# Routed experts of a two-layer language-model tower: gate and up with weights as the stationary side, features on partitions, and VectorE copying a block's weights

## The chip, the cores and the metric

One Trainium2 chip, one of its cores; the whole tower is one program. The metric is device microseconds of that core from the program's first to its last instruction with what the runtime lays around it; lower is better.

## What is computed

4096 tokens (4 sequences of 1024) of 192 features pass an embedding, an attention with softmax, a first mixture of experts (layer 0), a linear attention and a second mixture (layer 1). The part that the change touches is the routed experts of both layers:

```python
# layer 0: the best of 8 experts for each token, 512 hidden features
oe = jax.nn.silu(xe @ w1[e]) * (xe @ w2[e]) @ w3[e]
# layer 1: the best 2 of 8 for each token, 384 hidden features, and a shared expert for all tokens
out = jax.nn.silu(xf @ wg.T) * (xf @ wu.T) @ wd.T
```

All of it is float32 on the chip. A float32 matmul of the program is executed as two passes, each with a weight load (LDWEIGHTS) and a matmul record of its own; a transpose is one pass.

## The kernel before

`route` sorts the tokens by expert into blocks of 128 slots, so that each block has one expert; empty slots point at a spare row. `experts(layer)` then goes over the blocks in pairs: u = 0 and 1 are the two blocks of a pair, k counts the pairs, 20 in layer 0 and 36 in layer 1. F is the number of hidden features, FC = F/128 is 4 in layer 0 and 3 in layer 1. The five engines run loops of their own and meet through semaphores that count pairs or blocks. All experts' weights lie in SBUF: `up_a` holds 128 of the 192 rows of gate and up, `up_b` the other 64 rows of both, `down` the third matrix.

**TensorE**, a pair (`step`, L1695's loop), in this order:

- `full_rows` (L1646): gate and up of both blocks over 128 rows. The transposed tokens `xt` are the stationary side and the expert's weights move, 4 matmuls F columns wide; the result has tokens on partitions. The weights' address depends on the block's expert and is read from a register.
- `transpose_x` (L1628): the next pair's tokens, gathered in `x`, 4 transposes.
- `transpose_g` (L1653): the product `g` of this pair, 2 x FC transposes, since the down projection needs features on partitions.
- `half_rows` (L1639): the next pair's gate and up over the other 64 rows; the two matmuls of a block use the upper and the lower 64 rows of the array. Its weights are `w_b`, a copy that GpSimd makes for each block.
- `down_project` (L1662): 2 x FC matmuls of 192 columns into one PSUM bank.

**ScalarE** takes silu of gate (L1496) and copies the transposed tokens out of PSUM (L1490). **VectorE** multiplies silu by up (`product`, L1521), copies the transposed product out of PSUM (`copy_g`, L1528), and takes the result of a pair into `y` with the two blocks' row numbers in `to_rows` (`take_y`, L1536 and L1537).

**GpSimd** (POOL) issues the indirect DMAs and copies `w_b`. One turn of its loop is `fetch(k, k - 3)` and `scatter_y(k - 2, 0)`: copy the pair's token numbers (L1405), gather block 0's tokens (L1399), scatter block 1 of an older pair (L1430), copy `w_b` of block 0 (L1394), gather block 1, copy `w_b` of block 1, scatter block 0 of a pair. `fetch(k)` begins when TensorE has transposed pair k - 1; the copies wait for `half_rows(k - 1)`. Two blocks may add to neighbouring or spare rows, so every scatter waits until the one before it has landed in `y_rows`:

```python
                if u == 0:
                    pool.wait_ge(y_done, START + 2 * (k + 1))
                    if not isinstance(k, int) or k > 0:
                        pool.wait_ge(y_scattered[1], 16 * k)
                else:
                    pool.wait_ge(y_scattered[0], 16 * (k + 1))
```

After layer 0's last scatter the linear attention loads `y_rows` (L1824). In layer 1 TensorE goes on with the shared expert (L1014 to L1017 and L1029) while VectorE mixes the rows that come back.

Of the kernel before, what the change touches and what calls it, by code (L numbers as in the profile page):

```python
# [24 lines left out]
P = 128  # L25
D = 192
# [11 lines left out]
E = 8  # L38
# [1307 lines left out]
def experts(nc, a, s, layer, k_top, x_tokens, y_rows, out):  # L1346
# [4 lines left out]
    with ExitStack() as ctx:  # L1351
        new_sem = s.semaphores

        def sb(name, shape, dt=F32):
# [17 lines left out]
        (x_ps, xt_done, half_done, gate_ps, silu_done, up_ps, g_done, g_ps, g_t_done, y_ps, y_done,  # L1372
         w_b_done, tokens_taken) = (new_sem(f"ex{layer}_{n}") for n in (
             "x_ps", "xt", "half", "gate_ps", "silu", "up_ps", "g", "g_ps", "g_t", "y_ps", "y", "w_b", "tokens_taken"))
# [12 lines left out]
        PS_X, PS_GATE, PS_UP, PS_G, PS_Y = 0, 1, 3, 5, 7  # L1387

        @block.gpsimd
        def _(pool):  # L1390
# [30 lines left out]
            def scatter_y(k, u):  # L1421

                if u == 0:
                    pool.wait_ge(y_done, START + 2 * (k + 1))
                    if not isinstance(k, int) or k > 0:
                        pool.wait_ge(y_scattered[1], 16 * k)
                else:
# [11 lines left out]
            fetch(2)  # L1439
            scatter_y(0, 0)  # L1440
# [74 lines left out]
        def _(dve):  # L1515
            def product(k, u):
# [3 lines left out]
                dve.wait_ge(g_ps, START + 2 * k)  # L1520
# [9 lines left out]
            def take_y(k):  # L1530

                dve.wait_ge(y_ps, START + k + 1)
                if not isinstance(k, int) or k > 0:
                    for u in range(2):
                        dve.wait_ge(y_scattered[u], 16 * k)
                nc.vector.tensor_copy(to_rows[:], s.slot_rows[:, bass.ds(2 * k, 2)]).then_inc(y_done, 1)  # L1536
                nc.vector.tensor_copy(y[:].rearrange("p u d -> p (u d)"), ps[:, PS_Y, 0:2 * D]).then_inc(y_done, 1)  # L1537

            def step(k):
                product(k, 0)  # L1540
                product(k, 1)
                copy_g(k, 0)
                copy_g(k, 1)
# [33 lines left out]
            step(0)  # L1577
            take_y(0)
            step(1)
            with dve.Fori(2, PAIRS) as k:  # L1580
                take_y(k - 1)
                step(k)
            take_y(PAIRS - 1)
# [17 lines left out]
        def _(pe):  # L1601
# [8 lines left out]
            class Weights:  # L1610
# [4 lines left out]
                def up(self, u, which):  # L1615
                    return up_a[:, which, bass.ds(self.e[u], 1), :].rearrange("p o f -> p (o f)")

# [14 lines left out]
            def half_rows(k):  # L1632

                pe.wait_ge(xt_done, START + k + 1)
                pe.wait_ge(g_done, START + 2 * k)
# [7 lines left out]
            def full_rows(k, w):  # L1643
                for v, bank, done in ((0, PS_GATE, gate_ps), (1, PS_UP, up_ps)):
                    for u in range(2):
                        nc.tensor.matmul(ps[:, bank + u, 0:F], xt[:, u, v, :], w.up(u, v), start=False, stop=True  # L1646
                                         ).then_inc(done, 1)

            def transpose_g(k):
                for u in range(2):  # L1650
                    pe.wait_ge(g_done, START + 2 * k + u + 1)
                    for c in range(FC):
                        last = nc.tensor.transpose(ps[:, PS_G + u, c * P:(c + 1) * P], g[:, u, c * P:(c + 1) * P],  # L1653
                                                   s.ident[:])
                    last.then_inc(g_ps, 1)

            def down_project(k, w):
                pe.wait_ge(y_done, START + 2 * k)
                for u in range(2):
                    pe.wait_ge(g_t_done, START + 2 * k + u + 1)  # L1660
# [945 lines left out]
```

## Time and profile before

| | |
|---|---|
| median of 3 runs | 1745.13 us (1743.96 to 1750.24) |
| profiled execution, span | 1743.6 us, 28478 instructions |
| profiled execution, its own time | 1743.6 us: the profile tells its span alone, and the lowest run of the three is 0.4 us above that |
| busy share of the span | PE 89%, PEld 47%, DVE 62%, ACT 37%, POOL 25% |
| layer 0, first to last gate and up stage | 814.74 to 999.30 us |
| layer 1, first to last gate and up stage | 1416.90 to 1689.34 us |

PE is TensorE's matmuls, PEld its weight loads, which run beside them; DVE is VectorE, ACT ScalarE, POOL GpSimd, SP the engine that issues plain DMAs. Times in the views count from the first instruction of the span. In a timeline a row is a group of like instructions that follow each other: start, time from its first start to its last end, engine, line, operation, tiles out<-in, count, and in brackets how long the engine was idle before it and what ended that. Neighbouring matmul rows overlap by their drains, so a stage's length is taken from its start to the start of the next.

### The profile page before, as it was taken

To read this page: it belongs to the slowest core of one execution; us is meant where nothing else is said; L and a number is where in the kernel's file an instruction comes from. 1 tells how busy PE (TensorE), PEld (TensorE's weight loads), DVE (VectorE), ACT (ScalarE), POOL (GpSimd) and SP (SyncE) were. 2 spreads that over 40 slices of the span, in tenths; PEclk is the share of its full clock that TensorE was granted. 3 is DMA by queue.
4 is the path that set the end of the run, shared out by engine and by line. 5 is a ranking of instruction groups with operands and counts; after the bars stand their busy time and mean duration, and the time that the engine had idled before them with its cause. 6 is when DMAs were issued, how large, how long until landed. Compare 5 with 4: busy or idle time off the path is not lost. (4 is left out here: it accounts for less than half of the span.)

```text
span 1743.6 us, 28478 instructions
## 1 busy us (share of the span) xinstructions
PE 1547.9 (89%) x8868; PEld 811.2 (47%) x8869; DVE 1072.4 (62%) x2326; ACT 640.4 (37%) x947; POOL 436.7 (25%) x521
## 2 busy tenths in 40 slices
PE   4879999999999998675999947999989699999997
PEld 2421222222222221673666624676865356666654
DVE  5978998999899980464333355745524733333336
ACT  3412777776777778212111111121123312122111
POOL 6661000000000000102555442000000236666640
PEclk9865999999999999776999968998989789999999
DMA  2550111011011100811111121000003201111116
GB/s 80 166 156 8 32 37 36 22 35 35 27 37 36 37 1 6 240 46 45 41 41 41 36 73 31 10 11 10 20 10 100 82 25 52 52 52 52 50 39 222
DMA packets 67224, 92.82 MB, mean 53 GB/s; under 512 B 12246, under 2 KB 52377, under 8 KB 66121
## 3 DMA queue, kind: packets, MB, share of 16 engines
q1 hardware_dynamic: 54856, 66.67, 13.3%
q0 software_dynamic: 12288, 25.18, 5.0%
q8 instruction: 40, 0.66, 0.2%
q14 instruction: 40, 0.32, 0.1%
HBM read 61.82 MB, written 29.98 MB: 53 GB/s over the span
## 5 line engine op out<-in xcount | busy, mean ns | idle before, releaser
L585 DVE TENSOR_REDUCE sa_half_max<-psum 128x1 f32<-128x512 f32 x768 | 490.5, 685 | 34.8 <-PE psum L690 29.1
L642 ACT ACTIVATE sa_probs<-psum 128x1024 f32<-128x1024 f32 x384 | 371.9, 1022 | 136.5 <-PE psum L680 135.3
L680 PE MATMUL psum<-q_stack,k_stack 97*128 97x512 bf16 (+1 forms) x768 | 205.7, 387 | 7.7 <-ACT sa_probs L642 6.3
L713 PE MATMUL psum<-sa_probs,sa_v_ext 128*32 128x512 f32 x1536 | 207.1, 612 | 0.6 <-ACT sa_probs L642 0.6
L690 PE MATMUL psum<-k_stack,q_stack 64*128 64x512 bf16 x768 | 183.6, 413 | 9.2 <-PEq L185 8.5
L1646 PE MATMUL psum<-w_e_up_a,ex_xt 128*128 x448 | 172.1, 527 | 0.0
L690 PEld LDWEIGHTS psum<-k_stack,q_stack 64*128 64x128 bf16 x768 | 41.3, 93 | 269.9 <-DVE sa_half_max L585 154.7
L1496 ACT ACTIVATE ex_silu<-psum 128x384 f32<-128x384 f32 (+1 forms) x112 | 59.3, 529 | 289.9 <-PE psum L1646 287.1
L1536 DVE COPY ex_to_rows<-slot_rows 128x2 uint32 (+1 forms) x56 | 12.3, 219 | 214.9 <-DMA y_rows<-ex_y,ex_to_rows 122.2
L1662 PE MATMUL psum<-w_e_down,ex_g_t 128*128 x752 | 137.2, 334 | 0.5 <-DVE ex_g_t L1528 0.5
L1662 PEld LDWEIGHTS psum<-w_e_down,ex_g_t 128*128 128x128 f32 x752 | 120.7, 190 | 34.5 <-issue 34.5
L1430 POOL DMA_INDIRECT y_rows<-ex_y,ex_to_rows x112 | 110.8, 989 | 101.7 <-DVE ex_y L1537 73.5
L1399 POOL DMA_INDIRECT ex_x<-x_tokens,ex_tokens x112 | 110.7, 988 | 54.8 <-POOL ex_tokens L1405 35.5
L1521 DVE TENSOR_TENSOR ex_g<-ex_silu,psum 128x384 f32<-128x384 f32 (+1 forms) x112 | 67.1, 602 | 89.9 <-PE psum L1646 78.4
L574 POOL COPY sa_v_ext<-v_nat 128x512 f32 x12 | 7.3, 614 | 429.8 <-PE psum L713 429.5
L1646 PEld LDWEIGHTS psum<-w_e_up_a,ex_xt 128*128 128x128 f32 x448 | 84.2, 192 | 60.4 <-issue 32.2
L680 PEld LDWEIGHTS psum<-q_stack,k_stack 97*128 97x128 bf16 (+1 forms) x768 | 60.7, 98 | 106.7 <-ACT sa_probs L642 52.0
L1639 PE MATMUL psum<-ex_w_b,ex_xt 64*128 64x384 f32 (+1 forms) x448 | 98.2, 557 | 3.5 <-ACT ex_xt L1490 2.6
L1153 POOL TENSOR_TENSOR sh_work<-sh_work 128x512 f32<-128x512 f32 x6 | 11.1, 1855 | 315.2 <-ACT sh_work L1213 304.4
L1528 DVE COPY ex_g_t<-psum 128x384 f32<-128x384 f32 (+1 forms) x112 | 63.7, 604 | 15.9 <-PE psum L1653 13.4
L1490 ACT COPY ex_xt<-psum 128x512 f32<-128x512 f32 x56 | 32.8, 586 | 100.0 <-PE psum L1628 100.0
L1394 POOL COPY ex_w_b<-w_e_up_b 128x384 f32 (+1 forms) x112 | 61.7, 551 | 14.0 <-PE psum L1639 7.3
(294 smaller groups left out, 2121.7 us busy)
## 6 DMA issues: line engine op xcount, KB each, us to landing
q_stack<-qk_parts SPq DMA_DIRECT2D x144, 64.0 KB, 2.1
k_stack<-qk_parts SPq DMA_DIRECT2D x144, 64.0 KB, 2.1
attn<-y_rows SPq DMA_DIRECT2D x24, 384.0 KB, 4.5
qk_parts<-qk_split SPq DMA_DIRECT2D x16, 384.0 KB, 3.0
x_tokens<-x SPq DMA_DIRECT2D x16, 384.0 KB, 2.6
qk_parts<-qk_split SPq DMA_DIRECT2D x16, 192.0 KB, 4.1
w_e_down<-e_down SPq DMA_DIRECT2D x1, 3072.0 KB, 32.9
out<-h SPq DMA_DIRECT2D x8, 384.0 KB, 4.4
```

The costliest lines, as they stand in the source:

```text
L585: nc.vector.tensor_reduce(half_max[:, g, hd, qt, half:half + 1], slot, AX.X, ALU.max).then_inc(ring_free[r], 1)
L642: nc.scalar.activation(probs[:, st % 2, 2 * pair:2 * pair + 2, :], ps[:, 2 * pair:2 * pair + 2, :], ACT.Exp, scale=SCALE0).then_inc(exp_do ...
L680: last = nc.tensor.matmul(ps[:, hd, :], kst[rows, g, hd, kt * P:(kt + 1) * P], qst[rows, g, hd, half * HALF:(half + 1) * HALF], start=True ...
L690: last = nc.tensor.matmul(ps[:, 4 + r, :], qst[rows, g, hd, qt * P:(qt + 1) * P], kst[rows, g, hd, half * 512:(half + 1) * 512], start=Tru ...
L713: last = nc.tensor.matmul(ps[hd * W:(hd + 1) * W, OUT, :], v_ext[:, g, kt, hd, :], probs[:, st % 2, hd, :], start=(kt == 0), stop=(kt == T ...
L1399: pool.indirect_dma_start(out=x[:, u, :], out_offset=None, in_=x_tokens, in_offset=bass.IndirectOffsetOnAxis(ap=tokens[:, u:u + 1], axis=0 ...
L1430: pool.indirect_dma_start(out=y_rows, out_offset=bass.IndirectOffsetOnAxis(ap=to_rows[:, u:u + 1], axis=0), in_=y[:, u, :], in_offset=None ...
L1521: nc.vector.tensor_tensor(g[:, u, :], silu[:, u, :], ps[:, PS_UP + u, 0:F], ALU.mult).then_inc(g_done, 1)
L1528: nc.vector.tensor_copy(g_t[:, u, :], ps[:, PS_G + u, 0:F]).then_inc(g_t_done, 1)
L1639: last = nc.tensor.matmul(ps[:, bank + u, 0:F], xt[rows_of, u, v, :], w_b[rows_of, u, :], start=True, stop=False)
L1646: nc.tensor.matmul(ps[:, bank + u, 0:F], xt[:, u, v, :], w.up(u, v), start=False, stop=True).then_inc(done, 1)
L1662: last = nc.tensor.matmul(ps[:, PS_Y, u * D:(u + 1) * D], g_t[:, u, c * P:(c + 1) * P], w.down(u, c), start=(c == 0), stop=(c == FC - 1))
```

## The change

Gate and up now have the weights as the stationary side and the transposed tokens as the moving side, in chunks of 128 features, so that the result has features on partitions and the product needs no transposes: `transpose_g`, `copy_g` and `g_t` are gone. `full_rows` takes its weights from `w_a`, a copy of the block's 128 x 2 x F weights that VectorE makes from `up_a`. `down_project` runs for one block at a time, into a PSUM bank of its own, block 0 ahead of `half_rows` and block 1 behind it; `take_y` runs per block. GpSimd's turn is put in another order, and it scatters both blocks of pair k - 2 in the turn of pair k.

```diff
+        w_a = sb("w_a", [P, 2, 2, F])
-        g_t = sb("g_t", [P, 2, F])
...
@@ gpsimd
                 take_tokens(k)
                 gather_x(k, 0)
+                gather_x(k, 1)
+                if scattered is not None:
+                    scatter_y(scattered, 0)
+                pool.wait_ge(half_done, START + k)
+                own_weights(k, 0)
+                own_weights(k, 1)
                 if scattered is not None:
                     scatter_y(scattered, 1)
-                pool.wait_ge(half_done, START + k)
-                own_weights(k, 0)
-                gather_x(k, 1)
-                own_weights(k, 1)
...
+                pool.wait_ge(y_done, y_taken(k, u))
+                if u == 1:
                     pool.wait_ge(y_scattered[0], 16 * (k + 1))
+                elif not isinstance(k, int) or k > 0:
+                    pool.wait_ge(y_scattered[1], 16 * k)
...
-            with pool.Fori(3, PAIRS) as k:
-                fetch(k, k - 3)
-                scatter_y(k - 2, 0)
-            scatter_y(PAIRS - 3, 1)
+            with pool.Fori(2, PAIRS) as k:
+                fetch(k, k - 2)
@@ vector
-            def copy_g(k, u):
-                dve.wait_ge(g_ps, START + 2 * k + u + 1)
-
-                dve.wait_ge(y_ps, START + k)
-                nc.vector.tensor_copy(g_t[:, u, :], ps[:, PS_G + u, 0:F]).then_inc(g_t_done, 1)
...
+            def take_y(k, u):
+
+                dve.wait_ge(y_ps, START + 2 * k + u + 1)
                 if not isinstance(k, int) or k > 0:
+                    dve.wait_ge(y_scattered[u], 16 * k)
+                nc.vector.tensor_copy(to_rows[:, u:u + 1], s.slot_rows[:, bass.ds(2 * k + u, 1)]).then_inc(y_done, 1)
+                nc.vector.tensor_copy(y[:, u, :], ps[:, PS_Y + u, 0:D]).then_inc(y_done, 1)
+
+            def full_weights(k, u):
+
+                e = dve.value_load(s.owner[0:1, bass.ds(2 * k + u, 1)], min_val=0, max_val=E - 1)
+                if not isinstance(k, int) or k > 0:
+                    dve.wait_ge(up_ps, START + 2 * (k - 1) + u + 1)
+                nc.vector.tensor_copy(w_a[:, u], up_a[:, :, bass.ds(e, 1), :].rearrange("p w o f -> p w (o f)")
+                                      ).then_inc(w_a_done, 1)
+
+            def step(k, following):
+                for u in range(2):
+                    product(k, u)
+                    if following:
+                        full_weights(k + 1, u)
+                for u in range(2):
+                    take_y(k, u)
@@ tensor
             def half_rows(k):
...
                 for u in range(2):
-                    for bank, v, rows_of in ((PS_GATE, 1, HIGH), (PS_UP, 0, LOW)):
-                        last = nc.tensor.matmul(ps[:, bank + u, 0:F], xt[rows_of, u, v, :], w_b[rows_of, u, :],
-                                                start=True, stop=False)
+                    if not isinstance(k, int) or k > 0:
+                        pe.wait_ge(g_done, START + 2 * (k - 1) + u + 1)
+                    for c in range(FC):
+                        cols = slice(c * P, (c + 1) * P)
+                        for bank, v, rows_of in ((PS_GATE, 1, HIGH), (PS_UP, 0, LOW)):
+                            last = nc.tensor.matmul(ps[:, bank + u, cols], w_b[rows_of, u, cols], xt[rows_of, u, v, :],
+                                                    start=(c == 0), stop=False, skip_group_check=True)
...
+            def full_rows(k):
+                for u in range(2):
+                    pe.wait_ge(w_a_done, START + 2 * k + u + 1)
+                    for v, bank, done in ((0, PS_GATE, gate_ps), (1, PS_UP, up_ps)):
+                        for c in range(FC):
+                            last = nc.tensor.matmul(ps[:, bank + u, c * P:(c + 1) * P], w_a[:, u, v, c * P:(c + 1) * P],
+                                                    xt[:, u, v, :],
+                                                    start=False, stop=True, skip_group_check=True)
+                        last.then_inc(done, 1)
...
             def step(k, following):
...
                     transpose_x(k + 1)
-                transpose_g(k)
+                down_project(k, 0, w)
                 if following:
                     half_rows(k + 1)
-                down_project(k, w)
+                down_project(k, 1, w)
```

How the instructions move, in layer 0's loops (in layer 1 the widths are 384 for 512, 768 for 1024, and the counts 3 for 4). On GpSimd, a turn of the loop from the token numbers on; L1399 gathers, L1430 scatters, L1394 copies `w_b`. Before:

```order
L1405 COPY ex_tokens<-slot_tokens 128x2
L1406 REGISTER_ALU
L1399 DMA ex_x<-x_tokens,ex_tokens 128x192
L1428 ISA
L1430 DMA y_rows<-ex_y,ex_to_rows 4224x192
L1393 REGISTER_ALU
L1393 TENSOR_LOAD owner
L1393 ISA x2
L1394 ISA
L1394 COPY ex_w_b<-w_e_up_b 128x512
L1399 DMA ex_x<-x_tokens,ex_tokens 128x192
```

And of the change, from the same place, where the lines are L1409, L1403, L1435 and L1398:

```order
L1409 COPY ex_tokens<-slot_tokens 128x2
L1410 REGISTER_ALU
L1403 DMA ex_x<-x_tokens,ex_tokens 128x192 x2
L1429 ISA
L1433 REGISTER_ALU
L1435 DMA y_rows<-ex_y,ex_to_rows 4224x192
L1397 REGISTER_ALU
L1397 TENSOR_LOAD owner
L1397 ISA x2
L1398 ISA
L1398 COPY ex_w_b<-w_e_up_b 128x512
```

Both gathers now stand ahead of the turn's scatters. Behind these rows come, before, the second copy and the scatter of another pair's block 0; now the second copy and the scatter of the same pair's block 1.

On TensorE, the loop of the pairs. Before, behind the gate and up stage:

```order
L1628 MATMUL psum<-ident,ex_x 128x128 x4
L1651 ISA
L1653 MATMUL psum<-ident,ex_g 128x128 x4
L1651 REGISTER_ALU
L1653 MATMUL psum<-ident,ex_g 128x128 x4
L1634 REGISTER_ALU
L1636 ISA
L1639 MATMUL psum<-ex_w_b,ex_xt 128x512 x4
```

And of the change, from the start of the down projection of block 0 (L1662) on; L1643 is `half_rows`:

```order
L1660 ISA
L1662 ISA
L1662 MATMUL psum<-w_e_down,ex_g 128x192
L1662 ISA
L1662 MATMUL psum<-w_e_down,ex_g 128x192
L1662 ISA
L1662 MATMUL psum<-w_e_down,ex_g 128x192
L1662 ISA
L1662 MATMUL psum<-w_e_down,ex_g 128x192
L1635 REGISTER_ALU
L1636 ISA
L1643 MATMUL psum<-ex_xt,ex_w_b 128x128 x16
```

The transposes of `g` are gone, half of the down projection stands in their place, and 4 matmuls of 512 columns have become 16 of 128.

## Rows read from the trace of the kernel before

**Rows 1.** Windows: both expert loops, first to last gate/up stage, and what follows.
```profile
814.74:999.30 184.56, 183.41 (x838) 115.69 (x837) 62.45 (x112) 33.85 (x57) 98.65 (x129) 1.00 0.15 42
999.30:1014.78 15.48, 7.77 (x34) 4.74 (x32) 4.01 (x8) 1.19 (x2) 3.83 (x4) 0.83 0.08 25
1416.90:1689.34 272.44, 265.32 (x1333) 182.88 (x1332) 98.79 (x208) 54.92 (x105) 178.19 (x241) 1.00 0.17 50
1689.34:1695.67 6.33, 5.87 (x27) 3.99 (x27) 2.83 (x6) 0.98 (x2) 1.94 (x2) 1.00 0.05 16
```

**Rows 2.** Timeline, PE alone, one pair of layer 0.
```profile
864.32 3.60 PE L1646 MATMUL psum<-w_e_up_a,ex_xt 128*128 x8
867.75 0.60 PE L1628 MATMUL psum<-ident,ex_x 128*128 128x128 f32 x4
868.19 1.22 PE L1653 MATMUL psum<-ident,ex_g 128*128 128x128 f32 x8
869.34 1.99 PE L1639 MATMUL psum<-ex_w_b,ex_xt 64*128 64x512 f32 x8
871.26 2.87 PE L1662 MATMUL psum<-w_e_down,ex_g_t 128*128 x16
873.96 0.59 PE L1646 MATMUL psum<-w_e_up_a,ex_xt 128*128 x1
```

**Rows 3.** Timeline, PE alone, one pair of layer 1.
```profile
1501.89 2.74 PE L1646 MATMUL psum<-w_e_up_a,ex_xt 128*128 x8
...
1505.91 1.56 PE L1639 MATMUL psum<-ex_w_b,ex_xt 64*128 64x384 f32 x8
1507.40 2.22 PE L1662 MATMUL psum<-w_e_down,ex_g_t 128*128 x12
1509.45 0.49 PE L1646 MATMUL psum<-w_e_up_a,ex_xt 128*128 x1
```

**Rows 4.** Timeline, POOL alone, one turn in layer 1.
```profile
1505.24 0.19 POOL L1405 COPY ex_tokens<-slot_tokens 128x2 uint32 x1 [0.27 <-PE psum L1628]
1506.20 0.98 POOL L1399 DMA_INDIRECT ex_x<-x_tokens,ex_tokens  x1 [0.77 <-POOL ex_tokens L1405]
1507.48 0.99 POOL L1430 DMA_INDIRECT y_rows<-ex_y,ex_to_rows  x1 [0.30 <-issue]
1508.46 0.52 POOL L1394 COPY ex_w_b<-w_e_up_b 128x384 f32 x1
1509.15 1.00 POOL L1399 DMA_INDIRECT ex_x<-x_tokens,ex_tokens  x1 [0.16 <-issue]
...
1511.55 1.00 POOL L1430 DMA_INDIRECT y_rows<-ex_y,ex_to_rows  x1 [0.89 <-DVE ex_y L1537]
```

**Rows 5.** Timeline at full clock: 128-column passes on 32 rows; 102-column passes' weight loads.
```profile
1045.10 1.06 PE L2187 MATMUL psum<-ra_feat_b,ra_qk 32*128 32x128 f32 x16
...
1287.41 5.43 PEld L2241 LDWEIGHTS psum<-ra_context,ra_q_feat 128*128 128x128 f32 x48 [0.76 <-issue]
```

**Rows 6.** Tiles x and y: issue to landing of gathers, then of scatters.
```profile
DMA to landing us min/median/max: 2.5/2.7/4.9
...
DMA to landing us min/median/max: 2.3/2.4/3.0
```

**Rows 7.** Timeline: a gather of the embedding, right behind another one like it.
```profile
10.37 0.95 POOL L233 DMA_INDIRECT h<-table,ep_ids  x1 [0.30 <-issue]
```

**Rows 8.** Timeline, POOL alone, the last pair's two scatters of layer 0.
```profile
1008.93 0.96 POOL L1430 DMA_INDIRECT y_rows<-ex_y,ex_to_rows  x1 [3.58 <-DVE ex_y L1537]
1012.00 0.96 POOL L1430 DMA_INDIRECT y_rows<-ex_y,ex_to_rows  x1 [2.12 <-DMA y_rows<-ex_y,ex_to_rows]
```

**Rows 9.** Line L297, VectorE's cast from SBUF to SBUF: min/median/max ns.
```profile
L297 DVE CAST qk_split<-ep_rest x24: 426/427/1262, 24.1 to 102.5; 128x512 bf16<-128x512 f32 x24
```

**Rows 10.** Timeline: such a cast, and a gather that starts under it.
```profile
44.96 0.43 DVE L297 CAST qk_split<-ep_rest 128x512 bf16<-128x512 f32 x1
...
45.11 1.09 POOL L233 DMA_INDIRECT h<-table,ep_ids  x1 [0.30 <-issue]
```

More of the change, by code:

```diff
@@ L1369, in experts @@
         g = sb("g", [P, 2, F])
-        g_t = sb("g_t", [P, 2, F])
         y = sb("y", [P, 2, D])
-        (x_ps, xt_done, half_done, gate_ps, silu_done, up_ps, g_done, g_ps, g_t_done, y_ps, y_done,
-         w_b_done, tokens_taken) = (new_sem(f"ex{layer}_{n}") for n in (
-             "x_ps", "xt", "half", "gate_ps", "silu", "up_ps", "g", "g_ps", "g_t", "y_ps", "y", "w_b", "tokens_taken"))
+        (x_ps, xt_done, half_done, gate_ps, silu_done, up_ps, g_done, y_ps, y_done,
+         w_a_done, w_b_done, tokens_taken) = (new_sem(f"ex{layer}_{n}") for n in (
+             "x_ps", "xt", "half", "gate_ps", "silu", "up_ps", "g", "y_ps", "y", "w_a", "w_b", "tokens_taken"))
         x_landed = [new_sem(f"ex{layer}_x_landed{u}", start=0) for u in range(2)]
@@ L1518, in product @@
                 dve.wait_ge(up_ps, START + 2 * k + u + 1)
-                dve.wait_ge(g_ps, START + 2 * k)
+                dve.wait_ge(y_ps, START + 2 * k)
                 nc.vector.tensor_tensor(g[:, u, :], silu[:, u, :], ps[:, PS_UP + u, 0:F], ALU.mult
                                         ).then_inc(g_done, 1)
-            def copy_g(k, u):
-                dve.wait_ge(g_ps, START + 2 * k + u + 1)
-                dve.wait_ge(y_ps, START + k)
-                nc.vector.tensor_copy(g_t[:, u, :], ps[:, PS_G + u, 0:F]).then_inc(g_t_done, 1)
-            def take_y(k):
-                dve.wait_ge(y_ps, START + k + 1)
-                if not isinstance(k, int) or k > 0:
[L1534 to L1543, printed above, removed]
+            def take_y(k, u):
+                dve.wait_ge(y_ps, START + 2 * k + u + 1)
+                if not isinstance(k, int) or k > 0:
+                    dve.wait_ge(y_scattered[u], 16 * k)
[14 more added lines that the diff above has]
+                    take_y(k, u)
             def mix(c):
@@ L1576, in _ @@
                 shared_add(nc, dve, s, c)
[L1577 to L1583, printed above, removed]
+            dve.wait_ge(s.experts_loaded, START + 16 * s.n_expert_loads)
+            for u in range(2):
+                full_weights(0, u)
+            step(0, True)
+            with dve.Fori(1, PAIRS - 1) as k:
+                step(k, True)
+            step(PAIRS - 1, False)
             chunks_mixed = 0
@@ L1643, in full_rows @@
[L1643 to L1649, printed above, removed]
-                for u in range(2):
[L1651 to L1660, printed above, removed]
-                    for c in range(FC):
-                        last = nc.tensor.matmul(ps[:, PS_Y, u * D:(u + 1) * D], g_t[:, u, c * P:(c + 1) * P],
-                                                w.down(u, c), start=(c == 0), stop=(c == FC - 1))
+                    if not isinstance(k, int) or k > 0:
+                        pe.wait_ge(g_done, START + 2 * (k - 1) + u + 1)
@@ L1664, in down_project @@
+            def down_project(k, u, w):
+                pe.wait_ge(g_done, START + 2 * k + u + 1)
+                if not isinstance(k, int) or k > 0:
+                    pe.wait_ge(y_done, y_taken(k - 1, u))
+                for c in range(FC):
+                    last = nc.tensor.matmul(ps[:, PS_Y + u, 0:D], g[:, u, c * P:(c + 1) * P], w.down(u, c),
+                                            start=(c == 0), stop=(c == FC - 1))
                 last.then_inc(y_ps, 1)
@@ L1668, in step @@
                 w = Weights(k)
-                full_rows(k, w)
+                full_rows(k)
                 if following:
-                    if not isinstance(k, int):
-                        for u in range(2):
-                            load_owner(k + 1, u)
+                    for u in range(2):
+                        load_owner(k + 1, u)
                     transpose_x(k + 1)
-                transpose_g(k)
+                down_project(k, 0, w)
                 if following:
                     half_rows(k + 1)
-                down_project(k, w)
+                down_project(k, 1, w)
             def shared(units):
@@ L1694, in _ @@
             half_rows(0)
-            with pe.Fori(0, PAIRS - 1) as k:
+            step(0, True)
+            with pe.Fori(1, PAIRS - 1) as k:
                 step(k, True)
@@ L2424, in experts_names @@
 def experts_names(layer):
-    names = [f"ex{layer}_{n}" for n in ("x_ps", "xt", "half", "gate_ps", "silu", "up_ps", "g", "g_ps", "g_t", "y_ps",
-                                        "y", "w_b", "tokens_taken")]
+    names = [f"ex{layer}_{n}" for n in ("x_ps", "xt", "half", "gate_ps", "silu", "up_ps", "g", "y_ps", "y", "w_a",
+                                        "w_b", "tokens_taken")]
     if layer == 1:
```

16 lines of the change are left out of this document (4 added, 12 removed).

## The prediction

> **What bounds the kernel now.** I read the windows first, then TensorE's timeline of one pair in each layer, then GpSimd's. In both expert loops TensorE hardly rests: 183.41 busy of 184.56 us in layer 0 and 265.32 of 272.44 in layer 1, at full clock, while VectorE is busy for a third and GpSimd for 98.65 and 178.19 [rows 1]. The loops have 19 and 35 steps from first to last gate and up stage, 9.71 and 7.78 us a step. In the timeline the reader takes each stage from its start to the next one's: in layer 0 gate and up over 128 rows take 3.43, the transposes of x 0.44, those of g 1.15, the half rows 1.92, the down projection 2.70, together 9.64 [rows 2]. In layer 1 the first takes 2.58 to the start of the transposes, which the stages around it leave, the half rows 1.49, the down projection 2.05, and the pair 7.56 [rows 3]. So a step is the sum of TensorE's stages, and the change attacks that sum. But GpSimd is the engine to watch: it works through a fixed chain of indirect DMAs, and a turn in layer 1 shows little room in it [rows 4].
>
> **TensorE's step after.** Removed: the transposes of g, 1.15 in layer 0 (7.56 less 2.58, 0.44, 1.49 and 2.05 leaves 1.00 in layer 1), with VectorE's copies behind them. The columns that move through the array for gate and up stay the same, but in passes of 128 columns with a weight load each. Two bounds: if the loads hide, a pass costs a quarter of one of 512 columns, 3.43/8/4 = 0.107; the dearest near row is a load every 5.43/48 = 0.113 us with 102 columns, and two passes side by side on different rows of the array, 16 records in 1.06, give 0.12 to 0.13 with their drain [rows 5]. I take 0.112, since a stream pays the drain once. Then:
>
> - Layer 0: 32 passes, 3.58; transposes of x 0.44; half rows in 16 rounds of two side by side, 1.79, and the 0.21 by which today's 1.92 exceeds 4 x 0.427, 2.00; the down projection in two halves 2.70. Sum 8.72; I take 8.75 (8.5 by the low price, 9.0 with a little lost at each turn).
> - Layer 1: 24 passes 2.69, 0.44, 12 rounds and 0.21 make 1.55, 2.05. Sum 6.73.
>
> Waits on the way: the product of block 0 is ready while block 1's gate and up run, so the first half of the down projection needs no gap; that half (1.02 in layer 1) takes the place of the transposes of g (1.00) as cover for ScalarE's copy of x, under which TensorE showed no gap [rows 2]. Without that cover the half rows would wait for the copy.
>
> **VectorE's copies.** 1024 and 768 elements a block. The nearest row is a cast of 512 elements from SBUF to SBUF in 0.427 [rows 9]; twice and 1.5 times that are upper ends, 0.85 and 0.64, and no copy is shorter than the cast. I take 0.70 and 0.56, near the top, as the fixed part is paid once. Two of them, two products, two small takes a pair are at most 5 us of a step; the copy for pair k + 1 begins when pair k's block has been used and is needed a step later. So in itself it costs nothing; the cover is the rest of the step, and without it each copy would stand on the path at its full length.
>
> **GpSimd's turn after.** Its order is token numbers, gather, gather, scatter, copy, copy, scatter, and each DMA is part of the chain. From the token numbers to the first gather 0.96 [rows 4]; gather to gather 0.95 + 0.30 = 1.25 [rows 7]; gather to scatter 1.28 [rows 4]. The second scatter of the pair must see the first one land: 3.07 between their starts, which the end of layer 0 shows with GpSimd idle between [rows 8]; the scatter's 0.99 and two copies of 0.52 [rows 4], 2.0, fit inside. Then its own 0.99. Sum 7.55, in both layers. Before, this landing was hidden: between the scatters of a pair lay the next turn's token numbers and a gather.
>
> That is less than TensorE's 8.75 in layer 0 and more than its 6.73 in layer 1. **So layer 1 changes its bound**: TensorE waits in every step for the second gather, which starts 2.2 us into the turn and lands 2.7 later, at 4.9 [rows 6]. From there the transposes, the two halves and the half rows take 4.0 and gate and up 2.7, so TensorE is back 1 us early and waits again. Copies of `w_b` are ready at about 5.6, before the half rows start at 6.4. Longest landings, up to 4.9 [rows 6], eat TensorE's slack and not GpSimd's turn.
>
> A gather that began under VectorE's cast took 1.09 instead of 0.95 [rows 7, 10], and a cast behind a GpSimd operation took up to 1.262 instead of 0.427 [rows 9]: the two engines do hinder each other, the DMA by 0.14. Of the two copies a turn, one falls near the first scatter and the other near GpSimd's copies, where 1 us of slack lies before the landing. I add 0.14 once: 7.7. Bounds: 7.55 with none, 8.8 with both copies at full length.
>
> **The sum**, against the profiled span of 1743.6 (the median of the runs is 1.5 above it):
>
> - Layer 0, 19 steps of 8.75 are 166.3 against 184.56 [rows 1]: -18.3.
> - Layer 0, start: nothing lies between the first turn's gathers any more: -0.5. End: from the last gate and up stage to the next stage 15.48 [rows 1], with the last scatter issued at 1012.00 [rows 8]. Now block 0's result leaves while block 1's is made, and no transposes lie between: before, scatter 0 started 9.63 after that stage's start [rows 1, 8], 3.43 and 2.70 of it gate and up and down, and of the other 3.5 I put 2.0 on the transposes and copies of g and 1.5 on taking and issuing the result (an estimate). After: 3.58, 1.35 and 1.5 put scatter 0 at 6.4, scatter 1 at 9.5, landed 2.4 later [rows 6] at 12, against 15: -3.0.
> - Layer 1: turn 2 of GpSimd begins 3.3 after the first gate and up stage begins (2.69, 0.44 and the time to see it); 33 turns of 7.7 are 254.1; then 4.9 and 4.0 to the last gate and up stage: 266.3 against 272.44 [rows 1]: -6.1. The first turns have no scatters, which is why 33 and not 35 count.
> - Layer 1, end: from there to the shared expert 6.33 [rows 1] shrinks by the transposes and their copies to about 4.7: -1.6. What follows is moved whole.
>
> Together -29.5: 1714 for the span, **1716 for the median**. TensorE's stages alone would promise 19 x 0.96 + 35 x 1.05 = 55 us; about half of that stays in GpSimd's turn.
>
> **Rivals.**
>
> *GpSimd is quicker than its chain.* If the next DMA is prepared while the landing is awaited, so that the second scatter starts at the landing (2.4) or sooner, the turn is 6.85. 33 x 0.85 less: 1688. For: scatter behind gather shows preparation under other work [rows 4]. Against: both scatters of rows 8 had nothing else to do, and took 3.07.
>
> *VectorE's copies block GpSimd* (the other side). Place: layer 1's turn, whose every DMA is on the path. Price: two copies a turn, 0.64 each at the upper end, all of it on the chain: 8.8, +1.1 x 33 = +36; in layer 0 7.55 + 2 x 0.8 = 9.1 passes TensorE's 8.75, +6. That gives 1716 + 42 = 1758, slower than before. It decides when a turn in layer 1 exceeds about 8.5, that is 0.95 of blocking a turn. For: the 1.262 of rows 9 is such a block in the other direction. Against: the one kind of DMA seen under a cast lost 0.14 [rows 10], and half of the copies' time meets slack. The Trainium skill speaks for this rival: "SBUF — State Buffer", section "SBUF: two separate sides", has VectorE and GpSimd share one port pair by an exclusive lock, held by a two-port copy for its whole length, during which GpSimd writes no descriptors; by that rule the sum is this rival's, and the row of the gather agrees with a lock only for the part that it lost.
>
> *The clock falls in layer 1*, where TensorE now rests 1 us of 7.7. At half clock its step is 13.4: 1716 + 33 x 5.7 = 1904. Against: the same columns pass in about the same time as before, and layer 1 kept full clock all through [rows 1].
>
> *The copies run at one element a cycle.* Then they are longest but leave GpSimd alone: 33 x 0.14 less, 1712; inside the main case.
>
> **How the numbers follow.** A measurement of this kernel tells 0.5% from no change, 8.7 us: below 1736.4 is faster, above 1753.9 slower. Forecast with a turn of 7.5 to 8.3 and a step of 8.5 to 9.0, 1706 to 1738: 0.70. Quick GpSimd, 1688: 0.10. Blocking, 1738 to 1765: 0.14. Clock: 0.04. Anything else, such as weight loads that don't hide at 128 columns: 0.02. The range that leaves out two in ten reaches from the quick rival, 1686, to the top of the forecast, 1738. Faster: nearly all of 0.70, 0.10: 0.79. Blocking is split: 0.11 within, and with the clock 0.10 slower.
>
> **What the profile will show.** Right: layer 0's gate and up stages 8.7 to 8.8 apart with TensorE without a gap; layer 1's 7.6 to 7.8 apart with TensorE idle about 1 us ahead of the transposes of x, ended by the gather's landing; on GpSimd 3.1 between a pair's two scatters. A pass of 128 columns every 0.112. Wrong: layer 1's steps near 6.8 (landing hidden), GpSimd's DMAs or copies stretched by 0.5 and more under VectorE's copies, a clock below full in layer 1, or a gap in layer 0's step.

## The result and the profile after

The changed kernel takes 1722.55 us (median of 4 runs, 1719.16 to 1727.96) against 1747.68 for the kernel before on the same measurements (4 runs, 1743.96 to 1750.53): a ratio of 0.9858, 95% interval 0.9838 to 0.9878, faster by 25 us where 29.5 were forecast. The profiled execution spans 1717.5 us against 1743.6. Stretch by stretch the two spans differ like this:

| stretch, us | before | after | difference | the prediction's term |
|---|---|---|---|---|
| first instruction to layer 0's first gather | 804.7 | 799.2 | -5.5 | none |
| to the first gate and up stage | 10.0 | 9.9 | -0.1 | -0.5 |
| layer 0, first to last gate and up stage | 184.56 | 167.20 | -17.4 | -18.3 |
| layer 0, end | 15.48 | 12.11 | -3.4 | -3.0 |
| linear attention and routing | 402.1 | 402.2 | +0.1 | none |
| layer 1, first to last gate and up stage | 272.44 | 272.72 | +0.3 | -6.1 |
| layer 1, end, to the shared expert | 6.33 | 5.95 | -0.4 | -1.6 |
| the rest | 47.9 | 48.2 | +0.3 | none |

The first row is work that the change doesn't touch. In the profiled executions of the eight kernels below, which leave that stretch as it is (two of them with one more VectorE instruction in it), the first gather starts between 798.5 and 804.6: it is the scatter of one execution against another, and the two profiles shown lie at its ends. What the change did is in the other rows, 20.5 us: layer 0's three rows are 20.9, and layer 1 gave nothing. The page's head and TensorE's line of the changed kernel's profile (before, TensorE's matmuls had 89% of the span and its weight loads 47%):

```profile
span 1717.5 us, 32385 instructions
...
PE 1508.4 (88%) x10604; PEld 905.4 (53%) x10605; DVE 1095.7 (64%) x2439; ACT 640.7 (37%) x947; POOL 440.8 (26%) x521
```

The gather's line in the changed kernel (count, durations, first and last start), to set against a first start of 804.7 before:

```profile
L1403 POOL DMA_INDIRECT ex_x<-x_tokens,ex_tokens x112: 945/977/1281, 799.2 to 1655.1; - x112
```

The windows of the changed kernel that answer to [rows 1]. A row has the stretch and its length, then the busy time and the count of TensorE's matmuls, its weight loads, VectorE, ScalarE and GpSimd, then TensorE's granted clock (1.00 is 2.4 GHz), the DMA engines' busy share and GB/s:

```profile
809.09:976.29 167.20, 167.20 (x1598) 160.62 (x1597) 68.55 (x150) 33.84 (x57) 98.29 (x129) 1.00 0.17 47
976.29:988.40 12.11, 6.34 (x50) 6.04 (x48) 2.63 (x8) 1.19 (x2) 2.87 (x3) 0.93 0.08 25
1390.62:1663.34 272.72, 247.57 (x2242) 229.14 (x2241) 116.16 (x278) 54.91 (x105) 182.32 (x242) 1.00 0.17 50
1663.34:1669.29 5.95, 4.94 (x39) 4.57 (x37) 2.36 (x8) 0.98 (x2) 1.78 (x2) 1.00 0.10 33
```

In layer 0 TensorE is busy in every microsecond of the loop, as before. In layer 1 it now rests for 25 of 272.72, where it rested for 7: its work has shrunk and the time has not. TensorE's timeline of one pair of layer 0, against [rows 2]:

```profile
861.99 3.73 PE L1652 MATMUL psum<-ex_xt,ex_w_a 128*128 128x128 f32 x32
865.56 0.60 PE L1629 MATMUL psum<-ident,ex_x 128*128 128x128 f32 x4
866.00 1.47 PE L1662 MATMUL psum<-w_e_down,ex_g 128*128 x8
867.39 2.06 PE L1643 MATMUL psum<-ex_xt,ex_w_b 64*128 64x128 f32 x32
869.38 1.57 PE L1662 MATMUL psum<-w_e_down,ex_g 128*128 x8
870.78 0.38 PE L1652 MATMUL psum<-ex_xt,ex_w_a 128*128 128x128 f32 x2
```

From start to start: 3.57, 0.44, 1.39, 1.99, 1.40, together 8.79, in all steps but the first (8.94). The same of layer 1, against [rows 3]:

```profile
1466.23 2.84 PE L1652 MATMUL psum<-ex_xt,ex_w_a 128*128 128x128 f32 x24
1469.73 0.63 PE L1629 MATMUL psum<-ident,ex_x 128*128 128x128 f32 x4 [0.66 <-issue]
1470.19 1.14 PE L1662 MATMUL psum<-w_e_down,ex_g 128*128 x6
1471.34 1.61 PE L1643 MATMUL psum<-ex_xt,ex_w_b 64*128 64x128 f32 x24
1472.88 1.24 PE L1662 MATMUL psum<-w_e_down,ex_g 128*128 x6
1473.96 2.28 PE L1652 MATMUL psum<-ex_xt,ex_w_a 128*128 128x128 f32 x19
```

The step is 7.73, with a gap ahead of the transposes of x. GpSimd's turn at the same place, against [rows 4]:

```profile
1464.72 0.19 POOL L1409 COPY ex_tokens<-slot_tokens 128x2 uint32 x1
1465.69 1.00 POOL L1403 DMA_INDIRECT ex_x<-x_tokens,ex_tokens  x1 [0.78 <-POOL ex_tokens L1409]
1466.99 0.97 POOL L1403 DMA_INDIRECT ex_x<-x_tokens,ex_tokens  x1 [0.30 <-DVE ex_y L1531]
1468.27 1.00 POOL L1435 DMA_INDIRECT y_rows<-ex_y,ex_to_rows  x1 [0.30 <-issue]
1469.28 1.15 POOL L1398 COPY ex_w_b<-w_e_up_b 128x384 f32 x2
1471.40 0.99 POOL L1435 DMA_INDIRECT y_rows<-ex_y,ex_to_rows  x1 [0.97 <-DMA y_rows<-ex_y,ex_to_rows]
1472.40 0.19 POOL L1409 COPY ex_tokens<-slot_tokens 128x2 uint32 x1
```

0.97, 1.30, 1.28, 3.13 and 1.00 make a turn of 7.68, and GpSimd never waits for TensorE in it (0.30 stands ahead of a DMA that follows another, whatever is named beside it). The second gather starts at 1466.99 and lands 2.6 later, when the transposes start: the gap's end. Whether the 0.97 of idle time ahead of the second scatter is what holds the turn, or VectorE's copies, or the number of DMAs, is what the experiments ask.

### The profile page after: what moved, and what is told of

Same layout as the page of the kernel before. It is cut to its first block and busy times, and to the rows that moved or that the text cites. A ratio compares the mean times of both kernels' runs of the same rounds, so it can differ in the third digit from the quotient of the medians.

```text
span 1717.5 us, 32385 instructions
## 1 busy us (share of the span) xinstructions
PE 1508.4 (88%) x10604; PEld 905.4 (53%) x10605; DVE 1095.7 (64%) x2439; ACT 640.7 (37%) x947; POOL 440.8 (26%) x521
## 5 line engine op out<-in xcount | busy, mean ns | idle before, releaser
L1652 PE MATMUL psum<-ex_xt,ex_w_a 128*128 128x128 f32 x1504 | 178.3, 276 | 0.0
L1652 PEld LDWEIGHTS psum<-ex_xt,ex_w_a 128*128 128x128 f32 x1504 | 176.2, 193 | 0.4 <-issue 0.4
L1662 PE MATMUL psum<-w_e_down,ex_g 128*128 x752 | 146.0, 334 | 0.0
L1435 POOL DMA_INDIRECT y_rows<-ex_y,ex_to_rows x112 | 111.4, 995 | 91.2 <-DMA y_rows<-ex_y,ex_to_rows 61.1
L1530 DVE COPY ex_to_rows<-slot_rows 128x1 uint32 (+1 forms) x112 | 17.2, 154 | 173.3 <-PE psum L1662 172.0
L1403 POOL DMA_INDIRECT ex_x<-x_tokens,ex_tokens x112 | 110.6, 987 | 63.4 <-POOL ex_tokens L1409 44.4
L1662 PEld LDWEIGHTS psum<-w_e_down,ex_g 128*128 128x128 f32 x752 | 119.4, 190 | 6.6
L1643 PE MATMUL psum<-ex_xt,ex_w_b 64*128 64x128 f32 x1504 | 101.3, 283 | 1.5 <-ACT ex_xt L1491 1.3
L1643 PEld LDWEIGHTS psum<-ex_xt,ex_w_b 64*128 64x128 f32 x1504 | 91.3, 191 | 15.6 <-issue 13.3
L1538 DVE COPY ex_w_a<-w_e_up_a 128x768 f32 (+1 forms) x112 | 83.0, 741 | 21.2 <-issue 20.6
L1398 POOL COPY ex_w_b<-w_e_up_b 128x384 f32 (+1 forms) x112 | 64.8, 603 | 2.9 <-PE psum L1643 1.9
```

The lines of the kernel that those rows point to most:

```text
L1403: pool.indirect_dma_start(out=x[:, u, :], out_offset=None, in_=x_tokens, in_offset=bass.IndirectOffsetOnAxis(ap=tokens[:, u:u + 1], axis=0 ...
L1538: nc.vector.tensor_copy(w_a[:, u], up_a[:, :, bass.ds(e, 1), :].rearrange("p w o f -> p w (o f)")).then_inc(w_a_done, 1)
L1643: last = nc.tensor.matmul(ps[:, bank + u, cols], w_b[rows_of, u, cols], xt[rows_of, u, v, :], start=(c == 0), stop=False, skip_group_check ...
L1652: last = nc.tensor.matmul(ps[:, bank + u, c * P:(c + 1) * P], w_a[:, u, v, c * P:(c + 1) * P], xt[:, u, v, :], start=False, stop=True, ski ...
L1662: last = nc.tensor.matmul(ps[:, PS_Y + u, 0:D], g[:, u, c * P:(c + 1) * P], w.down(u, c), start=(c == 0), stop=(c == FC - 1))
```

## Experiments

All start from the changed kernel; "..." marks lines of a diff that are left out. A ratio is to the kernel before, measured along on the same chip (1746.44 for the first four kernels, 1743.36 for the last four, 1747.68 in the result above), so differences of a few us between kernels are read from the profiles. The steps quoted are the distances of TensorE's gate and up stages in layer 1, the median where one number is given.

**Token numbers copied during the landing.**

```diff
                 pool.wait_ge(x_ps, START + k)
-                take_tokens(k)
+                pool.nop(nofuse=True)
                 gather_x(k, 0)
...
                 own_weights(k, 1)
+                if following:
+                    for u in range(2):
+                        pool.wait_ge(x_landed[u], 16 * (k + 1))
+                    take_tokens(k + 1)
                 if scattered is not None:
                     scatter_y(scattered, 1)
...
```

> GpSimd copies the next pair's token numbers while it waits for the first scatter to land, not at the start of the next turn. If layer 1's turn is the chain of GpSimd's DMAs with that landing in it, the 0.97 from token numbers to the first gather leaves the chain and 1.28 from scatter to gather takes the place of 1.00: 1.28 + 1.30 + 1.28 + 3.13 = 7.0 a turn in place of 7.69, 33 times 0.69 = 23 us less, about 1699, with TensorE's gap ahead of the transposes of x nearly gone; layer 0 stays at 8.79 a step. If something else sets the turn (VectorE's copies, the gathers' landing), the wait ahead of the second scatter or of the gather grows by what is saved and the time stays at 1722.

Measured: 1713.37 us, ratio 0.9816 (0.9787 to 0.9845). The step falls from 7.71 to 7.32, not to 7.0. GpSimd's turn in this kernel:

```profile
1481.95 1.00 POOL L1403 DMA_INDIRECT ex_x<-x_tokens,ex_tokens  x1 [0.30 <-issue]
1483.25 0.97 POOL L1403 DMA_INDIRECT ex_x<-x_tokens,ex_tokens  x1 [0.30 <-DMA y_rows<-ex_y,ex_to_rows]
1484.53 1.00 POOL L1439 DMA_INDIRECT y_rows<-ex_y,ex_to_rows  x1 [0.30 <-issue]
1485.55 1.29 POOL L1398 COPY ex_w_b<-w_e_up_b 128x384 f32 x2
1486.79 0.18 POOL L1409 COPY ex_tokens<-slot_tokens 128x2 uint32 x1
1487.96 0.99 POOL L1439 DMA_INDIRECT y_rows<-ex_y,ex_to_rows  x1 [1.00 <-DVE ex_to_rows L1536]
```

What left the chain at the turn's start is gone as expected (scatter to gather 1.30). But the scatters are now 3.43 apart: the second starts 0.99 after the copy of the token numbers ends, and that copy ends at 1486.97, when the first scatter has just landed (2.4 after its start at 1484.53). So 1.30 + 1.30 + 1.28 + 3.43 = 7.31. The direction holds (the turn is the chain of GpSimd's own work); the size, 9 us of the 23 expected, missed by the way from that copy to the DMA behind it. The kernel waits there for the copy to be complete, which ahead of a gather takes 0.78; what makes 0.99 of it here is not shown.

**The scatters apart.**

```diff
                 gather_x(k, 0)
-                gather_x(k, 1)
                 if scattered is not None:
-                    scatter_y(scattered, 0)
+                    scatter_y(scattered, 1)
+                gather_x(k, 1)
                 pool.wait_ge(half_done, START + k)
                 own_weights(k, 0)
                 own_weights(k, 1)
-                if scattered is not None:
-                    scatter_y(scattered, 1)
...
-            with pool.Fori(2, PAIRS) as k:
-                fetch(k, k - 2)
+            fetch(2)
+            scatter_y(0, 0)
+            with pool.Fori(3, PAIRS) as k:
+                fetch(k, k - 3)
+                scatter_y(k - 2, 0)
+            scatter_y(PAIRS - 3, 1)
```

> GpSimd's scatters put back as before the change: block 1 of the older pair between the two gathers of the next turn, so that each landing passes under two other DMAs or a DMA and two copies. If the landing is what the turn waits for, scatter to scatter is 3.25 and 3.45 without idle time, and the next bound is the way from the transposes of x over the token numbers and both gathers to the next transposes: 0.27 + 0.96 + 1.28 + 1.28 + 2.7 + 0.46 = 7.0 a step, 23 us less, about 1699. If VectorE's copies or the number of DMAs set the turn, it stays at 7.69 and the time at 1722, within 3.

Measured: 1705.20 us, ratio 0.9766 (0.9738 to 0.9795), 17 us under the changed kernel; the step is 7.08. GpSimd's turn:

```profile
1482.88 0.99 POOL L1433 DMA_INDIRECT y_rows<-ex_y,ex_to_rows  x1 [0.17 <-issue]
1484.33 0.19 POOL L1409 COPY ex_tokens<-slot_tokens 128x2 uint32 x1 [0.45 <-PE psum L1631]
1485.27 0.98 POOL L1403 DMA_INDIRECT ex_x<-x_tokens,ex_tokens  x1 [0.75 <-DMA y_rows<-ex_y,ex_to_rows]
1486.56 0.99 POOL L1433 DMA_INDIRECT y_rows<-ex_y,ex_to_rows  x1 [0.31 <-issue]
1487.85 0.98 POOL L1403 DMA_INDIRECT ex_x<-x_tokens,ex_tokens  x1 [0.30 <-issue]
1488.83 0.97 POOL L1398 COPY ex_w_b<-w_e_up_b 128x384 f32 x2
1489.97 0.99 POOL L1433 DMA_INDIRECT y_rows<-ex_y,ex_to_rows  x1 [0.17 <-issue]
```

The same number of DMAs and copies, VectorE's copies untouched, and no idle time for a landing: the scatters are 3.68 and 3.41 apart with other work between. (The gather's 0.75 is the wait behind the token numbers, whatever is named beside it: a gather doesn't wait for a scatter, and the next turn's 0.77 is put down to `ex_tokens`.) GpSimd now waits for TensorE's transposes (0.45 ahead of the token numbers), which is the next bound that was expected. The landing behind the first scatter was what held layer 1. Of the 23 us expected 17 came: the expectation counted 33 regular steps at 0.69, but there are 25, each 0.63 shorter, and the last seven gave 3.4 us together.

**VectorE's copies made twice.**

```diff
-                nc.vector.tensor_copy(w_a[:, u], up_a[:, :, bass.ds(e, 1), :].rearrange("p w o f -> p w (o f)")
-                                      ).then_inc(w_a_done, 1)
+                source = up_a[:, :, bass.ds(e, 1), :].rearrange("p w o f -> p w (o f)")
+                nc.vector.tensor_copy(w_a[:, u], source).then_inc(w_once, 1)
+                dve.wait_ge(w_once, START + 2 * k + u + 1)
+                dve.nop(nofuse=True)
+                nc.vector.tensor_copy(w_a[:, u], source).then_inc(w_a_done, 1)
...
```

> VectorE makes each copy of the 128 rows' weights twice (the second after the first, before the signal). If GpSimd's chain with the landing sets layer 1 and the copies only cost VectorE its own time, the turn stays between 7.69 and 7.85 and the time within 0 to +5 us of 1722; layer 0's step stays 8.79. If VectorE's copies hold GpSimd off while they run, 1.5 us of copies more a turn lengthen layer 1's turn by 0.5 or more: over +17 us.

Measured: 1728.49 us, ratio 0.9901 (0.9874 to 0.9928), 6 us over the changed kernel, 1 more than the first theory's upper end. The median step is 7.73 against 7.71, and layer 0's stays 8.79. In the profile layer 1 takes 276.24, 3.5 more than in the changed kernel: 1.7 in the first 28 steps, 0.06 a step where the second theory wanted 0.5, and 1.9 in the last seven, where one step is 12.69 and one 10.59 (9.51 and 8.79 in the changed kernel), both with a part at half clock. In layer 0, 21 of GpSimd's DMAs start inside a copy and take 1.259 in the median, against 0.979 for those that meet none, and TensorE's step hides it; in layer 1, where the turn sets the step, only 10 of 142 do. Windows of the long step, from its gate and up stage on:

```profile
1605.70:1611.41 5.71, 2.84 (x27) 2.68 (x25) 3.81 (x8) 0.98 (x2) 3.24 (x4) 0.93 0.13 34
1611.41:1617.21 5.80, 5.80 (x35) 5.14 (x35) 0.42 (x2) 0.59 (x1) 3.72 (x6) 0.50 0.16 48
```

TensorE rested for 2.87 us in the first window, and in the second its granted clock is 0.50, 1.2 GHz. More on this step under the last heading.

**ScalarE makes the copies.**

```diff
@@ scalar
                 copy_x(k + 1)
+                for u in range(2):
+                    full_weights(k + 1, u)
...
+                nc.scalar.copy(w_a[:, u], up_a[:, :, bass.ds(e, 1), :].rearrange("p w o f -> p w (o f)")
+                                      ).then_inc(w_a_done, 1)
@@ vector
                     product(k, u)
-                    if following:
-                        full_weights(k + 1, u)
```

> ScalarE in place of VectorE copies the 128 rows' weights, behind its copy of x. If VectorE's copies cost GpSimd the 0.14 a turn that the prediction put on them, layer 1's turn falls from 7.69 to 7.55, 4.6 us less. If they cost GpSimd nothing that lies on its chain, the time stays within 2 us of 1722. If they block it in earnest, the turn falls by 0.5 or more, 17 us less. ScalarE has about 2 us of work in a step and takes some 2 us more, so it should hold nothing up.

Measured: 1721.06 us, ratio 0.9853 (0.9823 to 0.9882); layer 1 from first to last stage 272.60 against 272.72, the step 7.70. Without any copy of VectorE's near them, GpSimd's DMAs follow each other as before. VectorE's copies cost the turn nothing.

**Layer 0 alone.** Layer 1 runs the loops of the kernel before, layer 0 the changed ones.

```diff
-                experts(nc, a, s, 1, 2, s.x_tokens[1], y_rows[1], out)
+                experts_before(nc, a, s, 1, 2, s.x_tokens[1], y_rows[1], out)
...
```

> Layer 0 as changed, layer 1 as it was before the change. If the whole gain lies in layer 0 and its end, the time is that of the changed kernel within 3 us, 1722, and layer 1 takes 272 to 273 from first to last gate and up stage either way. If layer 1's form gave the 7.7 that the prediction put on it, the time is 7 us longer, about 1730.

Measured: 1722.79 us, ratio 0.9881 (0.9847 to 0.9915), and layer 1 takes 272.54 with a step of 7.56: the changed kernel's time with half of the change. The two ratios' intervals overlap and would leave room for some us; the profiles decide, which span 918.6 us from the first gather to the end here and 918.3 in the changed kernel. The gain is layer 0's.

**Empty slots read different rows.** The last blocks of a layer are partly or wholly empty, and their slots all read token 4095.

```diff
-            link(nc.vector.tensor_scalar(slot_row[:], slot_row[:], float(T - 1), None, ALU.min))
+            link(nc.vector.tensor_scalar(empty[:], slot_row[:], float(T), -float(T), ALU.is_ge, ALU.mult))
+            link(nc.vector.tensor_tensor(slot_row[:], slot_row[:], empty[:], ALU.add))
```

> The empty slots of the blocks read 128 different token rows, not all the last one (the rows that they make go to the spare rows as before). If the late gathers of the last pairs come from reading one row many times, and the first scatter of these turns is late because it waits behind such a gather, both land in 2.4 to 2.7 and the last four steps of layer 1 shrink from 8.08, 8.79, 8.61, 8.19 to 7.7: 2.9 us less, under what the time alone can tell, so the steps decide. If the scatters to the spare rows are slow by themselves, only the gathers change and the steps stay. The step of 9.51 before them stays in both cases.

Measured: 1721.51 us, ratio 0.9870 (0.9838 to 0.9903). The last four steps are 7.66, 7.62, 7.81 and 7.60. The step of 9.51 before them, expected to stay, was 11.54, with a part at half clock (last heading). Issue to landing (minimum, median, maximum) in these turns, in the changed kernel first the gathers, 1632 to 1660, and then the scatters, 1635 to 1662:

```profile
DMA to landing us min/median/max: 3.9/4.1/4.3
...
DMA to landing us min/median/max: 2.9/3.1/3.3
```

And in this kernel, the same two:

```profile
DMA to landing us min/median/max: 2.5/2.6/2.6
...
DMA to landing us min/median/max: 2.4/2.4/2.4
```

Only the gathers' addresses were changed, and the scatters came back to 2.4 with them: a scatter issued behind such a gather lands behind it. GpSimd's turn of the changed kernel at that place shows what it costs, 1.58 of idle time ahead of the second scatter where a regular turn has 0.97:

```profile
1638.11 0.97 POOL L1403 DMA_INDIRECT ex_x<-x_tokens,ex_tokens  x1 [0.30 <-issue]
1639.38 1.00 POOL L1435 DMA_INDIRECT y_rows<-ex_y,ex_to_rows  x1 [0.30 <-issue]
1640.40 1.29 POOL L1398 COPY ex_w_b<-w_e_up_b 128x384 f32 x2
1643.27 0.99 POOL L1435 DMA_INDIRECT y_rows<-ex_y,ex_to_rows  x1 [1.58 <-DMA y_rows<-ex_y,ex_to_rows]
```

**Two buffers of token numbers**, on top of the scatters apart; the diff is against that kernel. GpSimd's loop also takes two turns a pass here, so that each buffer has its place in the program.

```diff
-        tokens = sb("tokens", [P, 2], U32)
+        tokens = sb("tokens", [P, 2, 2], U32)
...
+                pool.wait_ge(tokens_taken, START + k + 1)
                 pool.wait_ge(x_ps, START + k)
-                take_tokens(k)
+                pool.nop(nofuse=True)
-                gather_x(k, 0)
+                gather_x(k, 0, turn)
                 if scattered is not None:
                     scatter_y(scattered, 1)
-                gather_x(k, 1)
+                gather_x(k, 1, turn)
+                if following:
+                    take_tokens(k + 1, turn + 1)
...
```

> The scatters apart as in the second experiment, and two buffers of token numbers, so that GpSimd copies the next pair's numbers a turn ahead and the way from one pair's transposes to the next loses the copy. If that way of 7.08 sets the step there, it falls by 0.2 to 0.4 and TensorE's own 6.85 is the bound: 33 times 0.23, 7 us less than that kernel, about 1698. If GpSimd's chain sets it, the step stays at 7.08 and the time at 1705.

Measured: 1697.39 us, ratio 0.9729 (0.9696 to 0.9761); the step is 6.92, and TensorE has no gap ahead of the transposes (busy in 172.89 of 173.00 us, 1413 to 1586). Its timeline, a pair of layer 1:

```profile
1483.67 2.84 PE L1663 MATMUL psum<-ex_xt,ex_w_a 128*128 128x128 f32 x24
1486.34 0.60 PE L1640 MATMUL psum<-ident,ex_x 128*128 128x128 f32 x4
1486.78 1.14 PE L1673 MATMUL psum<-w_e_down,ex_g 128*128 x6
1487.93 1.61 PE L1654 MATMUL psum<-ex_xt,ex_w_b 64*128 64x128 f32 x24
```

**Both**, the two buffers and the empty slots spread.

```diff
+        tokens = sb("tokens", [P, 2, 2], U32)
...
+            link(nc.vector.tensor_scalar(empty[:], slot_row[:], float(T), -float(T), ALU.is_ge, ALU.mult))
+            link(nc.vector.tensor_tensor(slot_row[:], slot_row[:], empty[:], ALU.add))
...
```

> The same with the empty slots' gathers spread over 128 rows. If the gathers of the last pairs are late by reading one row, about 3 us less than the kernel with two token buffers, about 1695; if not, the same as it.

Measured: 1695.37 us, ratio 0.9722 (0.9690 to 0.9755). The last four steps are 6.88 each and layer 1 takes 244.53 from first to last stage. This is the version that beats both kernels: 27 us under the changed one, and all of it is layer 1's.

## Why the prediction held, and where it did not

The time came out 6.5 us over the forecast of 1716, inside its range. By its steps:

- **Layer 0's step**: 8.79 against 8.75. Gate and up took 3.57 (3.58 forecast), the half rows 1.99 (2.00), so a pass of 128 columns every 0.112 was right; the down projection in two halves took 2.79, not 2.70. Of the 17.4 us, 18 regular steps gave 15.3 (9.64 to 8.79) and the first step 2.1 (11.02 to 8.94), so setting a regular step against the loop's mean did no harm here: the odd step shrank too. **End**: scatters 6.28 and 9.34 after the last stage's start where 6.4 and 9.5 were forecast, the stage that awaits the landing at 12.1 (12).
- **The change of bound in layer 1** was right: GpSimd's turn of 7.68 with the landing in it (7.7 forecast), a gap of TensorE's that the gather's landing ends, and 3.13 between the scatters (3.07). The gap is 0.49 to 0.71, with a median of 0.63, and not 1, since TensorE's own step is 6.88 and not 6.73: the halves of the down projection take 1.15 and 1.08 there, 2.22 for 2.05.
- **The 0.14 put on VectorE's copies** was not theirs: with the copies on ScalarE the step stays 7.70. The 0.13 by which 7.68 exceeds the sum of 7.55 is the gathers' 1.30 for 1.25, 3.13 for 3.07 and 0.01 on two others. The copies' lengths were right (0.70 in layer 0; 0.56 alone in layer 1). The two engines do hold each other off, and in layer 1's turn it is the copy that gives way:

```profile
1468.81 0.82 DVE L1538 COPY ex_w_a<-w_e_up_a 128x768 f32 x1 [0.33 <-issue]
```

It begins 0.54 after the start of the turn's first scatter (1468.27) and ends 1.36 after it; so do all 27 copies that begin 0.48 to 0.64 after such a start, each ending 1.36 after it. The median of all copies in layer 1 is 0.80, and VectorE has the slack. A DMA that starts inside a copy gives way in its turn. In layer 0 of the changed kernel 17 of the 19 that do start with less than 0.1 us of the copy left and take 0.994 to 0.999, against 0.977 for those that meet none; the two with 0.37 and 0.39 left take 1.217 and 1.281. In the kernel with two token buffers this is the rule, as with 0.35 left here:

```profile
1487.69 1.21 POOL L1403 DMA_INDIRECT ex_x<-x_tokens,ex_tokens  x1 [0.93 <-issue]
```

The rule that the prediction quoted from the Trainium skill ("SBUF — State Buffer", section "SBUF: two separate sides") would hold a DMA off for the whole copy, as the ports go to whichever starts first until its instruction ends. The traces agree for a DMA that starts well inside a copy: in the changed kernel and those with copies made twice and with two token buffers, 79 DMAs start more than 0.05 us behind a copy's start and with more than 0.1 of it left, and each loses that rest less 0.05 to 0.14. They don't agree where the two start together: with the copies made twice 29 copies begin within 0.13 us of a DMA's start, and the medians are 0.58 for the copy and 0.99 for the DMA, next to nothing lost. The rival failed by its price: it put each copy's whole length on layer 1's turn, where a single DMA of the changed kernel starts inside a copy, and takes 1.000.
- **Layer 1's term of -6.1** is the step that failed: +0.3 was measured. The forecast set 33 regular turns of 7.7 against 272.44, whose mean step of 7.78 it took for layer 1's step. But [rows 3] had the regular step already, 7.56; the rest of the mean is the first step, 9.10, and the last seven, 58.9 us together in the kernel before and 58.8 in the changed one. The sentence that late landings "eat TensorE's slack and not GpSimd's turn" was wrong: a scatter behind a late gather lands late too, and GpSimd waits for it. In the forecast's own terms: turn 2 begins 4.6 after the first stage for 3.3, the 33 turns take 257.6 for 254.1, though the regular one is 7.68, and from there to the last stage it is 10.5 for 8.9. Counted rightly, the turn of 7.7 is slower than the 7.56 that it replaces: 25 steps, +2.9; the first three, without scatters, 21.75 for 24.25, -2.5; the last seven -0.1.
- **Layer 1's end**: -0.4 for -1.6. The changed kernel's TensorE waits 1.01 us ahead of the shared expert until VectorE has taken the last block's result, and VectorE had waited 1.08 for a scatter's landing to free the buffer; the forecast had no such wait. The stretch behind it didn't pass the 0.4 on.
- That the sum still came near the time is partly luck: the two profiled spans differ by 26.1 us, of which 5.5 come from the stretch ahead of the experts. What the change does is 20.5 by the stretches, against 29.5 forecast, and just under the 21 to 28 that the interval of the medians allows.

Of the rivals, blocking by VectorE as a price on the time fell with two experiments, the quick GpSimd with the 3.13 in the trace. Copies at their upper lengths, 0.85 and 0.64, weren't seen. A fall of the clock happened in no regular step.

## What to carry to other kernels

When a change shortens the engine that sets a loop, write down the next engine's turn as a chain, landing waits included, and compare it with the regular step of before, not with the loop's mean: the mean hides odd steps at the ends that the change will keep. Two serial scatters want other work of the same queue between them in both directions around the loop; the reordering here put them back to back and gave away all that the new matmul form had won in layer 1 (35 steps of 7.56 less 6.88, 24 us, of which putting the scatters apart again gave back 17). Padding that reads one row many times delays whatever is queued behind it as well.

## What was not expected of the hardware

- A DMA on GpSimd starts 0.30 after the one before it ends, but later after something that it had to wait for: 0.78 from the token numbers to the gather, and 0.78 from the first scatter's landing (2.36 after 1468.27) to the second scatter at 1471.40. It is part of the 3.13, and by this sum a shorter landing would not remove it.
- A gather of 128 rows that are mostly one and the same row lands in 3.9 to 4.3, spread over 128 rows in 2.5 to 2.6.
- Every kernel here, the one before among them (9.93), has one long step, 8.35 to 12.69, at the same place, the 29th of layer 1: GpSimd does nothing for 1.7 to 2.7 us ahead of a gather that waits for nothing the profile shows (2.16 in the changed kernel, put down to "issue"). What holds GpSimd there stays open. TensorE rested 2.44 us in that step of the changed kernel and kept full clock (1.00). It rested 2.53 with the copies on ScalarE, 2.87 with them made twice and 2.94 with the empty slots spread, and behind each of these rests its granted clock fell: to 0.50 for 5.8 us with the copies made twice, and to a mean of 0.70 over the rest of the step in the other two. With the copies made twice it fell once more, behind a rest of 1.99, so the length of the rest alone doesn't tell when it falls.
